# A graph network step and a mixture of experts: the turn of the first expert sum placed behind all items, PSUM banks of the node products permuted

### What does this kernel compute?

```python
def _L0_gnn_ref(x, adj_mx, alpha_train, w, d, fc_in_w, fc_in_b, vt):
    x0 = x
    h = einsum('bnd,ed->bne', x, fc_in_w) + fc_in_b
    alph = sigmoid(alpha_train)[:, None]
    w_eff = w * clip(d, 0.0, 1.0) @ w.T
    dt = 1 / 8
    for _ in range(8):
        ax = einsum('nm,bmd->bnd', adj_mx, h)
        h = h + dt * (alph * 0.5 * (ax - h) + h @ w_eff - h + x0)
    return h

def _moe(tokens, router_w, w1, b1, w2, b2):      # 8 experts, top 2
    probs = softmax(tokens @ router_w.T)
    rw, re = top_k(probs, 2)
    rw = rw / max(rw.sum(-1), 1e-12)
    combine = zeros((N, E)).at[arange(N)[:, None], re].set(rw)
    out = tokens
    for e in range(E):
        hid = gelu(tokens @ w1[e] + b1[e], approximate=False)
        out = out + combine[:, e:e + 1] * (hid @ w2[e] + b2[e])
    return out

x = x + _L0_gnn_ref(layernorm(x), adj, ...)
x = x + _moe(layernorm(x), ...)
```

### What does the change do?

`turn_y(h, 0)`, the turn of the first graph's sum, moves on VectorE from behind item 11 to behind item 15 and the subtractions for the next group's transposed x0. The lists of banks are permuted: the node products 0, 1, 2, 3 went to banks 0, 3, 2, 1 and go to banks 3, 2, 0, 1, and the first Horner stage likewise. TensorE's wait for the first turn moves from ahead of node product 0 to ahead of node product 2. The wait for the second turn stays ahead of node product 3. The banks of the second x0 transposes and of the set-up's small products are exchanged to match.

```diff
-        GT_BANK = [0, 3, 2, 1]
-        Y1_BANK = [0, 3, 2, 1]
+        GT_BANK = [3, 2, 0, 1]
+        Y1_BANK = [3, 2, 0, 1]
         H8_BANK = [4, 5, 6, 7]
...
         UP_BANK, SUM_BANK = [4, 5, 6], [0, 1]
-        X0_BANK, X0_SETUP = [2, 5], [6, 7]
-        CREP_BANK, FR_BANK, V2_BANK = [1, 0, 3], [0, 2, 7], 0
+        X0_BANK, X0_SETUP = [0, 5], [6, 7]
+        CREP_BANK, FR_BANK, V2_BANK = [1, 3, 2], [3, 0, 7], 3
...
                     if Z_SCALE <= i < Z_SCALE + 2 and g is not None:
                         scale_z(g, 0, i - Z_SCALE)
-                    if i == ITEMS - 5 and more:
-                        turn_y(h, 0)
                     if i - 1 in Z_AT and g is not None and not more:
                         low_z(g, Z_AT.index(i - 1))
                 item_low(h, ITEMS - 1)
...
                         turn_z(g, b)
                     for b in range(GB):
                         low_turned(g + 1, b)
+                    turn_y(h, 0)
                     for b in range(GB):
                         low_turned_z(g, b)
                     low_gt(g + 1, 0, 0)
...
                     if s >= ITEMS and more:
                         if s == ITEMS:
                             pe.wait_ge(x0_lo, GB * (g + 1) + GB)
-                            pe.wait_ge(y_turned, GB * h + 1)
                         if s < ITEMS + NT:
                             nodes_product_tile(0, s - ITEMS)
                 if more:
                     nodes_product(1)
+                    pe.wait_ge(y_turned, GB * h + 1)
                     nodes_product(2)
                     logits(g)
                     pe.wait_ge(y_turned, GB * h + GB)
```

### What does the profiler show before the change?

One profiled execution on the slowest core, in us unless ns is written; L12 is line 12 of the kernel. 1 busy time (PEld: TensorE's weight loads), 2 busy tenths in 40 slices (PEclk: granted clock), 3 DMA queues, 4 the chain that ended last, 5 costly groups with the idle time before them and its releaser, 6 DMA issues.

```text
span 529.5 us, 9181 instructions
## 1 busy us (share of the span) xinstructions
PE 514.8 (97%) x2799; PEld 451.0 (85%) x2799; DVE 439.4 (83%) x1012; ACT 297.8 (56%) x533; POOL 112.8 (21%) x174
## 2 busy tenths in 40 slices
PE   5999999999999999999999999999999999999996
PEld 4687997997799888998899878988799888997775
DVE  6798777789967997789967997789977996589896
ACT  6324433449625884459535883459535882149584
POOL 1204004213150412212240412222240412021010
PEclk9999999999999999999999999999999999999999
DMA  4040011099326972198327962298327951161071
GB/s 133 2 119 1 0 41 40 27 269 225 61 59 146 287 141 61 45 264 209 59 59 175 265 137 59 59 275 188 55 59 196 242 99 20 45 228 49 2 239 41
DMA packets 139359, 62.04 MB, mean 117 GB/s; under 512 B 102614, under 2 KB 133964, under 8 KB 137420
## 3 DMA queue, kind: packets, MB, share of 16 engines
q1 hardware_dynamic: 139340, 61.81, 46.5%
HBM read 47.90 MB, written 13.89 MB: 117 GB/s over the span
## 4 chain that ended last, share of the span: by engine, by line
PE 83%; DVE 7%; DMA 3%; ACT 2%; issue 2%; SPq 2%; POOL 1%; DVEq 0%; ACTq 0%; POOLq 0%
PE bank L1126 21%; PE bank L1128 21%; PE bank L1127 20%; PE bank L1303 11%; PE bank L1310 6%; DMA x0q<-x_rows 2%; PE bank L1252 1%; DVE scs L670 1%; DVE bn L674 1%; DMA x_rows<-x 1%; ACT work L604 1%; DVE work L982 1%; SPq L338 1%; DVE Q L1094 1%; PE bank L1154 1%
## 5 line engine op out<-in xcount | busy, mean ns | idle before, releaser
L670 DVE TENSOR_TENSOR scs<-work,scs 128x512 fp32r<-128x512 f32 x132 | 98.6, 748 | 1.7 <-ACT scs L481 0.5
L604 ACT ACTIVATE work<-bank,cols 128x512 f32<-128x512 f32 x128 | 86.7, 678 | 16.0 <-PE bank L1128 15.8
L481 ACT ACTIVATE scs<-work 128x512 fp32r<-128x512 f32 x132 | 83.1, 630 | 20.4 <-DVE work L982 19.0
L1303 PE MATMUL bank<-scs,w2s 128*128 128x512 f32 x256 | 80.7, 396 | 0.0
L1128 PE MATMUL bank<-M,GT 128*128 128x384 f32 x192 | 64.2, 335 | 0.0
L1126 PE MATMUL bank<-M,GT 128*128 128x384 f32 x192 | 64.2, 334 | 0.0
L1127 PE MATMUL bank<-M,GT 128*128 128x384 f32 x192 | 64.2, 334 | 0.0
L982 DVE TENSOR_TENSOR work<-work,GT 128x512 f32<-128x512 f32 x90 | 60.9, 683 | 1.7 <-ACT work L604 0.9
L422 POOL TENSOR_TENSOR mv<-bn 128x8 f32<-128x8 f32 x16 | 6.9, 429 | 239.5 <-DVE bn L674 239.5
L1303 PEld LDWEIGHTS bank<-scs,w2s 128*128 128x128 f32 x256 | 47.7, 188 | 10.7
L481 ACT ACTIVATE GT<-bank 128x512 fp32r<-128x512 f32 x36 | 21.1, 595 | 58.3 <-PE bank L1128 55.7
(11 more groups left out here) (196 smaller groups left out, 1220.5 us busy)
## 6 DMA issues: line engine op xcount, KB each, us to landing
GT<-comb_rows SPq DMA_DIRECT2D x8, 1536.0 KB, 7.0
Q<-comb_rows SPq DMA_DIRECT2D x16, 512.0 KB, 7.1
GT<-comb_rows SPq DMA_DIRECT2D x7, 1024.0 KB, 5.7
xn<-in_x_dram SPq DMA_DIRECT2D x16, 256.0 KB, 4.0
GT<-comb_rows SPq DMA_DIRECT2D x7, 512.0 KB, 4.2
res_rows<-scr SPq DMA_DIRECT2D x12, 256.0 KB, 2.6
x_rows<-x SPq DMA_DIRECT2D x12, 256.0 KB, 2.6
x0q<-x_rows SPq DMA_DIRECT2D x24, 128.0 KB, 3.9
```

The source lines that it names most:

```text
L481: return nc.scalar.activation(dst, src, ACT.Copy)
L604: nc.scalar.activation(hid[:, i % 2, :], bank[UP_BANK[i % 3]][:, :], ACT.Gelu, bias=cols[:, B1_COL + e:B1_COL + e + 1]).then_inc(gelu_done, 1)
L670: return v.tensor_tensor(dst, src, hi.bitcast(FP32), ALU.subtract)
L1303: pe.matmul(bank[SUM_BANK[b]][:, :], w2s[:, k, e, :], scs[:, i % RING, 0, :], start=(e == 0 and k == 0), stop=False)
```

### What were the times without the change?

| | before |
|---|---|
| median of 3 runs | 532.05 us (531.63 to 532.14) |
| profiled execution | 531.63 us, span 529.5 us |
| TensorE (PE) busy | 514.8 us, 97% of the span |
| weight loads (PEld) | 451.0 us, 85% |
| VectorE (DVE) | 439.4 us, 83% |
| ScalarE (ACT) | 297.8 us, 56% |
| GpSimd (POOL) | 112.8 us, 21% |
| chain that ended last | PE 83%, DVE 7%, DMA 3% |

### What happened to the run time?

Run time stayed within half a per cent, down by 0.19%.

| | before | after |
|---|---|---|
| median of 16 runs | 531.98 us (530.95 to 533.05) | 530.92 us (530.33 to 531.93) |
| ratio, 95% interval | | 0.9981 (0.9973 to 0.9988) |
| profiled execution | 531.63 us, span 529.5 us | 530.91 us, span 528.8 us |
| PE busy | 514.8 us | 513.6 us |
| DVE busy | 439.4 us | 439.7 us |

The change makes the kernel faster by 0.19%, about 1.0 us. It is a small but clear gain: the interval leaves out 1. No engine has less work to do; TensorE has fewer stops.

The account below looks back on a forecast made before the run. The prediction took TensorE to bound the kernel, busy for 97% of the span. Closing a gap of 0.09 us in six loop iterations gave -0.5 us, with no other term: 531.6 us, range 530.7 to 532.5.

Parts of the forecast that it names:

- a change within 0.2%: Whole kernel: the time stays within 0.2% of before, chance 0.78; faster by more 0.15, slower by more 0.07.
- one gap, of 0.09 us: TensorE, third matmul to the next near the moved turn: 0.32 us instead of 0.23; closing it six times gives 0.5 us.
- the turn (0.7 us): VectorE in the items: the turn of the first sum takes 0.71 us, and the change takes it out there.
- 1.1 us of slowed subtraction: VectorE behind the turn: subtraction takes 1.79 us instead of 0.68 beside the GpSimd addition; about 1.1 us leave the items.
- the same 1.1 us: Tail: the GpSimd addition comes beside the subtractions there and can cost VectorE 1.1 us again.
- that product's start at 204.57: Tail: the third node product first wants the first sum at 204.57, 2.6 us after the turn's end near 202.
- The second turn: Tail: the second sum's turn, ending at 204.36, may slip to 205.5; the fourth product wants it near 207.5.
- The feared loss of 3 us: Tail: slowed VectorE delays second turn or subtraction before logits over 2 us; about 0.5 us per iteration, 535 us; slower 0.07.
- nothing from them in the set-up: Set-up: the permuted banks keep each bank's order of users, so no effect on time is expected.

### Why was the prediction right in its mechanism and half short in its size?

The forecast was 531.6 us, 0.5 us less than before, in a range of 530.7 to 532.5, and a change within 0.2% was called the most likely. The measured 530.92 us lies near the fast end of that range, and the change of 0.19% is within 0.2% only just, as its interval reaches to 0.27%.

The main cause of the measured 1.0 us: in each of six loop passes TensorE stopped for 0.08 to 0.28 us at the third matmul of item 11's down-projection, 1.06 us in sum, because VectorE's subtraction for it ended too late: the turn of the first sum ahead of it (0.63 us) and the GpSimd addition beside it (1.11 us) together used up a lead of 1.58 us. After the change all six stops are gone, and the passes take 1.09 us less in sum. Putting the turn back into the items, with the new banks kept, brought the stops back (0.90 us) and the time to 0.9999 of that before.

**Where TensorE loses time.** The prediction said that TensorE bounds the kernel and that one gap, of 0.09 us, could be closed in a pass. The place was right. It called the matmul item 12's, but it is item 11's. The kernel's lists of waits show the same: of seven waits of the weight load of this third matmul for VectorE, 2.8 us in all, the change left one of 0.7 us, which lies behind the loop.

**What makes VectorE late.** The prediction named the turn (0.7 us) and 1.1 us of slowed subtraction beside the GpSimd addition. The runs bear out both, and that it takes both. The table reads one pass of each kernel, the second, from the end of the subtraction to the start of the weight load that needs it. Its rows are the changed kernel; the kernel before with the addition held back until both sums are turned; the changed kernel with one more addition of the same size at the old place; and the kernel before.

| turn in the items | addition in the items | subtraction ends | weight load starts | time between | median of the runs |
|---|---|---|---|---|---|
| no | no | 193.58 | 195.16 | 1.58 us | 530.92 us |
| yes | no | 194.07 | 195.01 | 0.94 us | 530.54 us |
| no | yes | 195.09 | 195.35 | 0.26 us | 530.70 us |
| yes | yes | 195.14 | 195.19, due at 194.99 | -0.15 us | 531.98 us |

The due time is what the pace of the loads before it gives: in the other kernels this load starts 0.47 us after the start of the pair ahead of it, and here that pair starts at 194.52. From 1.58 us the turn takes 0.63 (the next instruction starts at 192.78 instead of 192.15) and the addition 1.11 (1.79 - 0.68), which leaves -0.16 us, near the -0.15 read. The third row has less left than 1.58 - 1.11 = 0.47 us because in that kernel's second pass VectorE was 0.2 us late for another reason (below); in its third pass, which lacks this, 0.47 us were left. Over all six passes at least 0.76 us were left with the turn alone and 0.25 us with the addition alone, and no stop followed. So either one may stand there without a cost. The view of weight loads on TensorE in the kernel before shows the late one (bracket: idle time and its releaser):

```profile
194.52 0.42 PEld L1303 LDWEIGHTS bank<-scs,w2s 128*128 128x128 f32 x2
195.19 0.19 PEld L1310 LDWEIGHTS bank<-scs,w2s 128*128 128x128 f32 x1 [0.25 <-DVE scs L670]
```

**Why the addition costs 1.1 us.** The addition ran from 193.01 to 194.59 on GpSimd in the kernel before, and the subtraction that began at 193.35 ended at 195.14, 0.55 us after the addition's end:

```profile
193.01 1.58 POOL L446 TENSOR_TENSOR outs<-outs,resq 128x512 f32<-128x512 f32 x1 [9.80 <-DVE outs L971]
```

In all six passes it took 1.78 or 1.79 us, and 0.68 with the addition held back. It waited for the addition rather than ran slowly beside it: with the extra addition in the changed kernel it began 0.44 us after the addition instead of 0.34, and ended again 0.55 us after the addition's end (195.09 against 194.54), as did the pair of subtractions in the changed kernel's tail (203.28 against 202.73). The Trainium skill, page "SBUF — State Buffer", section "Who interferes with whom", states that a VectorE instruction with two SBUF inputs contends with a GpSimd instruction that reads SBUF, since its second input comes through a read interface that both share, and that this lock is exclusive. The traces agree, also where the rule says that nothing happens: a subtraction with one input in PSUM, at 204.79 us in the changed kernel, takes 0.69 us beside an addition that runs from 204.65 to 205.94.

**The step that missed: the size.** The prediction took 0.09 us from one pass and multiplied by six, 0.5 us. That pass was one of the three mild ones. In the other three VectorE reached the turn 0.2 to 0.3 us later, counted from the pass's first up-projection (17.2 to 17.3 us instead of 17.0), and they lost 0.25 to 0.28 us each. What is nearly too late in one pass is wholly too late in another. Six rows instead of one would have given 1.06 us, and with it 531.0 us instead of 531.6; the measured time is 530.92. The 0.2 us arise between items 4 and 5, where VectorE scales z with the layer norm's factors from GpSimd. In the three late passes GpSimd finished them 8.7 to 8.8 us after the pass's first up-projection and VectorE started right behind, 0.03 to 0.04 us later; in the mild ones they were ready after 8.1 us, ahead of VectorE. The first GpSimd instruction of that chain takes 0.74 to 1.19 us in the late passes and 0.21 us in the mild ones; why it falls late only in some is open.

```profile
124.30 0.27 POOL L439 TENSOR_TENSOR shift<-mv,rstd 128x8 f32<-128x8 f32 x1
124.61 0.60 DVE L684 TENSOR_SCALAR scr<-Q,mv,rstd 128x128 f32<-128x128 f32 x2
```

**The tail.** The prediction said that the same 1.1 us would reappear there and be hidden. They did: the pair of subtractions takes 2.35 us instead of 1.29. The turn of the first sum ended at 201.00 us, and the third node product, which needs its bank, started at 203.96, a margin of 2.96 us. The prediction had put that product's start at 204.57, which is its fourth matmul; in the kernel before it started at 203.89. The second turn was expected to slip from 204.36 to as late as 205.5 and ended at 204.50, since VectorE comes to the tail 1.5 us earlier than before (its transposes of z start at 197.91 instead of 199.46). The feared loss of 3 us, for a second turn or a subtraction before the logits that comes too late, did not arise: the fourth node product, which needs the second turn, started at 207.63 us, 3.1 us after that turn, and the logits at 206.69 us, 3.4 us after the end of the subtractions that they need (203.28).

**The banks.** The prediction expected nothing from them in the set-up, and the run with the new banks and the turn in its old place shows nothing beyond its interval (531.79 us against 531.85 for the kernel before beside it, ratio 0.9990 to 1.0009). But without them the move could not be made: with the turn moved and the old banks the kernel took 577.14 us in one run, as the first node product, due near 204.5 us of that trace, waited 5.6 us for the bank of the sum.

**The strongest rival to the change.** With the turn left among the items and only the GpSimd addition held back until both sums were turned, the kernel took 530.54 us, 0.9975 of before (0.9966 to 0.9984). Its interval overlaps the change's, so it is not shown to be better, but one wait gives at least most of what the change gives.

### What carries over to other kernels?

When the bounding engine runs without pauses and its feeder has a lead, reckon the lead: the time from the feeder's end to the start that needs it, less every extra that is put in between. An extra costs nothing until the lead is used up, so look for the last one that tips it, and for what it releases on other engines: here the released addition cost the feeder nearly twice what the turn did. Read such a gap in every pass of the loop, not in one, as a lead near zero made it vary here by a factor of three.

### What did the runs show that was not expected?

A stop of 5.6 us costs TensorE more than the stop. With the turn moved and the old banks kept, the granted clock was 0.97 of 2.4 GHz in the stop and 0.50, the 1.2 GHz level, in the 2.7 us behind it, where matmuls of 512 columns started 0.43 us apart instead of 0.23. In three of the six passes the stretch at half clock was longer, 5.3 us in the first. Against the changed kernel the six passes took 45.4 us more: 33.4 us were stops, and 12 us came from the slow stretches. In the Trainium skill, page "TensorE: Matmul & The Clock Gate", section "What's actually happening", the clock of the array has just these two levels, the lower one after idleness; the trace agrees, with 0.50 behind the stop and 1.00 later in the pass.
